# VectorE's routing of an image pair cut into 17 pieces over the following chunks, and its row scaling into five slices

## The diff under test

VectorE's `route` had eight parts, of which the first seven ran from chunk 2 to chunk 5 of the routing pass and the last in chunk 6. It now has 17: two or three in each of the chunks 2 to 6, and the last three in chunk 0 of the next pass (`old` is the pair routed in the pass before). The scaling of the rows by their deviation, one operation over 25 tiles, becomes five over five tiles each, in chunks 3, 4 and 5. TensorE's products for the routing move later within the pass: the counts by expert to the end of chunk 4, the group counts and the expert prefixes to chunk 5, the two pieces of the group prefix to chunk 6. ScalarE's copy that widens the rows moves from chunk 4 to chunk 6. GpSimd's scatters, spread over chunks 0 to 6, are now spread over chunks 1 to 6.

```diff
-        ROUTE_AT = (0, 0, 5, 14, 14, 17, 17, 23, 31)
+        ROUTE_AT = (0, 0, 5, 7, 8, 11, 12, 14, 14, 14, 15, 17, 17, 18, 24, 24, 27, 31)
+        SLICES = 5
# software_pipeline
-                stage(*(pick(k) if ok(k) else None for k in (2, 1, 0, -1)))
+                stage(*(pick(k) if ok(k) else None for k in (2, 1, 0, -1, -2)))
# GpSimd
-                    if sca:
-                        if c == 0:
+                    if sca and c:
+                        if c == 1:
                             wait_apart(pool, s_rr, sca.n + 1)
                             wait_apart(pool, s_rw, sca.n + 1)
                             wait_apart(pool, s_pad, sca.n * 16 + 16)
-                        scatter_tiles(sca, c * TILES // NCH, (c + 1) * TILES // NCH)
+                        scatter_tiles(sca, (c - 1) * TILES // (NCH - 1), c * TILES // (NCH - 1))
# TensorE, after the convolution of a chunk
-                    if rou and c == 4:
-                        pe.wait_ge(s_oh, rou.n + 1)
-                        ... (counts by expert, s_tt)
-                    if rou and c == 5:
-                        pe.wait_ge(s_og, rou.n + 1)
-                        pe.wait_ge(s_pb, rou.n + 1)
-                        ... (group counts, s_t2)
+                    if rou and c == 6:
+                        group_piece(rou, 0)
# TensorE, after the row transposes of a chunk
                     if rou and c == 5:
-                        group_piece(rou, 0)
-                    if rou and c == 4:
+                        pe.wait_ge(s_og, rou.n + 1)
                         pe.wait_ge(s_of, rou.n + 1)
+                        ... (group counts, s_t2)
                         ... (expert prefixes, s_pf)
# TensorE, at the end of a chunk
-                    if rou and c == 5:
+                    if rou and c == 4:
+                        pe.wait_ge(s_oh, rou.n + 1)
+                        ... (counts by expert, s_tt)
+                    if rou and c == 6:
                         group_piece(rou, 1)
# ScalarE
-                    if rou and c == 4:
-                        act.wait_ge(s_sl, rou.n + 1)
+                    if rou and c == 6:
+                        wait(act, s_sl, (rou.n + 1) * SLICES)
                         A(units(rou)[:, :, 2, 0:C], units(rou)[:, :, 0, 0:C], ACT.Copy).then_inc(s_rw, 1)
# VectorE
+            def scale_rows(p, i):
+                k = slice(i * TILES // SLICES, (i + 1) * TILES // SLICES)
+                n = k.stop - k.start
+                both = units(p)[:, k, 0:2, 0:C]
+                V.tensor_tensor(both, both, images(rst[:])[:, k].unsqueeze(3).to_broadcast([P, n, 2, C]),
+                                ALU.mult).then_inc(s_sl, 1)
# VectorE, after the chunk's normalisation
-                    if rou and c == 2:
-                        route(rou, 0)
-                    if rou and c == 6:
-                        route(rou, 7)
+                    if old and c == 0:
+                        route(old, 14)
+                    if rou and c >= 2:
+                        route(rou, {2: 0, 3: 2, 4: 5, 5: 8, 6: 11}[c])
+                    if rou and c == 5:
+                        scale_rows(rou, 4)
# VectorE, after the first prelu of a chunk
-                    if rou and c in (3, 4, 5):
-                        route(rou, {3: 2, 4: 3, 5: 5}[c])
+                    if old and c == 0:
+                        route(old, 15)
+                    if rou and c >= 3:
+                        route(rou, {3: 3, 4: 6, 5: 9, 6: 12}[c])
+                    if rou and c == 4:
+                        scale_rows(rou, 1)
# VectorE, at the end of a chunk, after the row squares
-                    if rou and c == 2:
-                        route(rou, 1)
-                    if rou and c in (4, 5):
-                        route(rou, {4: 4, 5: 6}[c])
+                    if old and c == 0:
+                        route(old, 16)
+                    if rou and c >= 2:
+                        route(rou, {2: 1, 3: 4, 4: 7, 5: 10, 6: 13}[c])
+                    if rou and c in (3, 4):
+                        scale_rows(rou, 0 if c == 3 else 2)
+                    if rou and c == 4:
+                        scale_rows(rou, 3)
```

More of the change, by code:

```diff
@@ L277, in metaformer_kernel @@
         s_pf = sem("prefix_ready")
-        s_pb = sem("prefix_read")
         s_og = sem("group_onehot_ready")
@@ L715, in group_piece, with one_pass @@
                 last.then_inc(s_pq, 1)
-            def one_pass(cen, nor, con, rou):
+            def one_pass(cen, nor, con, rou, old):
                 alone = not (nor or con)
@@ L766, in one_pass @@
                             if second[g] and not before:
-                                wait(pe, s_rr, for_rows.n)
+                                wait(pe, s_pv, for_rows.n * NPIECE)
                             else:
@@ L780, in one_pass @@
                     if rou and c == 5:
-                        group_piece(rou, 0)
-                    if rou and c == 4:
+                        pe.wait_ge(s_og, rou.n + 1)
                         pe.wait_ge(s_of, rou.n + 1)
+                        for k in range(TILES):
+                            last = mm(PRE[0:TILES, TOT2:TOT2 + GROUPS], at_tile[:, TILES - 1 - k:2 * TILES - 1 - k],
+                                      onegroup[:, k, :], start=k == 0, stop=k == TILES - 1)
+                        last.then_inc(s_t2, 1)
                         mm(PRE[:, SUM0:SUM0 + E], ones[0:SLOTS, :], tile_tot[:, :], start=True, stop=True)
@@ L800, in one_pass @@
                            start=c == 0, stop=c == NCH - 1).then_inc(s_vp, 1)
-                    if rou and c == 5:
+                    if rou and c == 4:
+                        pe.wait_ge(s_oh, rou.n + 1)
+                        for e in range(E):
+                            last = mm(PRE[0:SLOTS, TOT0 + e:TOT0 + e + 1], onehot[:, :, e], ones[:, 0:1],
+                                      start=True, stop=True)
+                        last.then_inc(s_tt, 1)
+                    if rou and c == 6:
                         group_piece(rou, 1)
@@ L1099, in route @@
                     op(V.tensor_tensor(shifted[:], logit[:], spread(mx[:]), ALU.subtract), s_sh)
-                    both = units(p)[:, :, 0:2, 0:C]
-                    V.tensor_tensor(both, both, images(rst[:]).unsqueeze(3).to_broadcast([P, TILES, 2, C]), ALU.mult).then_inc(s_sl, 1)
                 if c == 2:
@@ L1107, in route @@
                     op(V.tensor_reduce(imin[:], cand[:], AX.X, ALU.min))
+                if c == 3:
                     op(V.tensor_tensor(onehot[:], over(iota8[:, :], E), spread(imin[:]), ALU.is_equal))
@@ L1111, in route @@
                     op(V.memset(onehot[LAST:P, SLOTS - 1, :], 0.0), s_oh)
+                if c == 4:
                     V.tensor_tensor(smaller[:], imin[:, 0:TILES], imin[:, TILES:SLOTS], ALU.min)
@@ L1116, in route @@
                     op(V.scalar_tensor_tensor(out=group[:], in0=group[:], scalar=-0.5, in1=larger[:], op0=ALU.mult, op1=ALU.add))
+                if c == 5:
                     op(V.tensor_tensor(onegroup[:], iota_group[:, :].unsqueeze(1).to_broadcast([P, TILES, GROUPS]),
@@ L1119, in route @@
                     op(V.memset(onegroup[LAST:P, TILES - 1, :], 0.0), s_og)
+                if c == 6:
                     dve.wait_ge(s_ex, p.n + 1)
@@ L1123, in route @@
                     op(V.reciprocal(prob[:], ssum[:]))
-                if c == 3:
+                if c == 7:
                     dve.wait_ge(s_tt, p.n + 1)
                     op(V.tensor_copy(tile_tot[:, :], PRE[0:SLOTS, TOT0:TOT0 + E]), s_of)
[L1127 to L1133, removed]
+                if c == 8:
                     three = lambda ap: ap.unsqueeze(2).to_broadcast([P, TILES, 3])
@@ L1136, in route @@
                     V.tensor_tensor(units(p)[:, :, :, TOKEN], three(tokf[:, :]), three(swapped[:, :]), ALU.subtract)
+                if c == 9:
+                    dve.wait_ge(s_pf, p.n + 1)
+                    dve.wait_ge(s_t2, p.n + 1)
+                    op(V.tensor_tensor(rowsel[:], PRE[:, 0:SLOTS * E].rearrange("p (s e) -> p s e", e=E),
+                                       over(base[:, :], E), ALU.add))
+                    V.tensor_tensor(base[:, :], base[:, :], PRE[:, SUM0:SUM0 + E], ALU.add)
+                    V.tensor_copy(tile_tot2[FILL_ROW:FILL_ROW + 1, :], fill[FILL_ROW:FILL_ROW + 1, :])
+                    V.tensor_scalar(tile_tot2[OPEN_ROW:KROWS, :], opened[OPEN_ROW:KROWS, :], -float(MID), None, ALU.add)
+                    op(V.tensor_copy(tile_tot2[0:TILES, :], PRE[0:TILES, TOT2:TOT2 + GROUPS]), s_t2c)
@@ new lines, in route, with piece @@
+                if c == 10:
+                    op(V.tensor_tensor(rowsel[:], rowsel[:], onehot[:], ALU.mult))
+                    op(V.tensor_reduce(posn[:], rowsel[:], AX.X, ALU.add))
+                def piece(q):
+                    n, k = PIECES[q], slice(piece_at[q], piece_at[q] + PIECES[q])
```

(69 more changed lines are left out.)

## What the kernel has to compute

```python
x = x + conv_ref(ln_c(x), ...)        # sign(x) conv3x3 sign(w), bn, prelu; sign conv1x1, bn, prelu
t = to_tokens(x)                      # (B, H*W, C)
t = t + ffn_ref(ln_t(t), ...)

def ffn_ref(h, gate_w, gate_b, w1, b1, w2, b2):
    probs = softmax(x @ gate_w + gate_b)
    idx = argmax(probs)
    prb = probs[idx]
    pos = (cumsum(one_hot(idx), axis=0) * one_hot(idx)).sum(-1) - 1
    kept = pos < C                    # C = ceil(1.25 * T / E)
    buf = zeros(E, C, D).at[idx, min(pos, C)].set(x, mode='drop')
    ybuf = relu(buf @ w1 + b1) @ w2 + b2
    return nan_to_num(ybuf[idx, pos] * (prb * kept))
```

## The kernel as it stood

| | |
|---|---|
| time, median of 3 runs | 2190.62 us (2180.64 to 2207.35) |
| the profiled execution, its span | 2197.59 us, 2195.7 us |
| TensorE busy, whole span | 1679.4 us (76%) |
| VectorE busy, whole span | 1515.6 us (69%) |
| ScalarE busy, GpSimd busy | 1098.5 us (50%), 1006.0 us (46%) |
| one steady pass of the first stage | 67.4 us (row scaling of one pair to that of the pair four later: 510.48 to 780.12 us) |
| VectorE busy from 400 to 600 us | 147.97 of 200 us |
| TensorE busy from 400 to 600 us, granted clock | 155.27 of 200 us, 0.85 |

### Profiler output for the unedited kernel

How to read it: one execution, slowest core, us unless ns; L and a number is a source line. 1 busy time by engine, 2 the same in 40 slices (tenths; PEclk the granted TensorE clock), 3 DMA queues, 4 the chain that set the end, 5 groups by cost and what they waited for, 6 DMA issues and landing times.

```text
span 2195.7 us, 39518 instructions
## 1 busy us (share of the span) xinstructions
PE 1679.4 (76%) x10341; PEld 902.0 (41%) x10341; DVE 1515.6 (69%) x3721; ACT 1098.5 (50%) x2610; POOL 1006.0 (46%) x1052
## 2 busy tenths in 40 slices
PE   7988777878779777776414888887878787888885
PEld 1433333333334333333212444554545454555453
DVE  3677777677776777767642666677767776777676
ACT  3755655554555545544312555555545454555442
POOL 2115554544545445454463454554444444444342
PEclk7988889878888788886656998999999999999896
DMA  9238766445554545342225554577777777777677
GB/s 231 57 74 164 157 139 144 127 102 141 133 123 115 93 102 129 89 102 74 78 68 176 146 151 140 162 201 235 229 221 232 224 251 231 227 232 235 213 228 233
DMA packets 302204, 351.62 MB, mean 160 GB/s; under 512 B 48452, under 2 KB 252452, under 8 KB 295940
## 3 DMA queue, kind: packets, MB, share of 16 engines
q1 hardware_dynamic: 260644, 264.23, 45.7%
q0 software_dynamic: 41120, 85.81, 12.5%
q10 hardware_dynamic: 320, 0.33, 0.1%
HBM read 179.70 MB, written 180.01 MB: 164 GB/s over the span
## 4 chain that ended last, share of the span: by engine, by line
PE 33%; DVE 20%; issue 18%; another core or an unknown queue 8%; ACT 6%; DMA 6%; POOL 5%; SPq 3%; ACTq 1%; DVEq 0%; POOLq 0%
PE bank L824 8%; PE bank L834 6%; PE bank L815 4%; PE bank L731 3%; PE bank L842 3%; POOL pairs_by_group L491 3%; DMA X<-weights_by_group 2%; DMA pairs_by_group<-ROWS,idx 2%; PE bank L693 2%; PE bank L799 2%; DVE ROWS L1101 2%; POOL X L485 2%; PE bank L777 2%; PE bank L754 2%
## 5 line engine op out<-in xcount | busy, mean ns | idle before, releaser
L522 POOL DMA_INDIRECT results_by_pair<-X,PAIRNO x462 | 461.9, 1000 | 533.5 <-ACT X L977 413.1
L491 POOL DMA_INDIRECT pairs_by_group<-ROWS,idx x400 | 402.3, 1006 | 115.7 <-issue 107.2
L485 POOL TENSOR_TENSOR X<-Z,X 128x448 f32 (+1 forms) x112 | 126.7, 1132 | 495.0 <-DVE Z L1246 487.8
L824 PE MATMUL bank<-X 64*128 64x256 f32 x1848 | 284.0, 427 | 65.4 <-DVE X L1267 24.7
L972 ACT ACTIVATE X<-bank,X 128x256 f32<-128x256 f32 x693 | 284.5, 473 | 88.9 <-PE bank L824 67.9
L965 ACT ACTIVATE X<-bank 128x256 f32<-128x256 f32 x231 | 89.9, 389 | 376.5 <-remote 210.5
L834 PE MATMUL bank<-X 128*64 128x256 f32 x1848 | 271.5, 418 | 5.2 <-ACT X L982 4.9
L815 PE MATMUL bank<-ident,X 128*64 128x128 f32 x1848 | 159.2, 294 | 150.9 <-DMA X<-weights_by_group 90.8
L915 ACT ACTIVATE N<-Z,cst 128x448 f32 (+1 forms) x112 | 74.6, 666 | 311.9 <-DVE Z L1212 283.6
L731 PE MATMUL bank<-S,WB 128*128 128x448 bf16 x1008 | 229.0, 375 | 0.0
L824 PEld LDWEIGHTS bank<-X 64*128 64x128 f32 x1848 | 177.3, 198 | 119.4 <-issue 109.1
(11 more groups left out here) (209 smaller groups left out, 2832.9 us busy)
## 6 DMA issues: line engine op xcount, KB each, us to landing
X<-weights_by_group SPq DMA_DIRECT2D x231, 258.5 KB
X<-pairs_by_group SPq DMA_DIRECT2D x231, 134.0 KB
pairs_by_group<-PAD SPq DMA_DIRECT2D x15, 1742.0 KB
X<-in_x_dram SPq DMA_DIRECT2D x16, 1568.0 KB
block_output<-X SPq DMA_DIRECT2D x112, 224.0 KB
ROWS<-block_output SPq DMA_DIRECT2D x16, 1568.0 KB
Z<-results_by_pair SPq DMA_DIRECT2D x16, 1568.0 KB
out_dram<-ROWS SPq DMA_DIRECT2D x16, 1568.0 KB
```

The costliest lines, as they stand in the source:

```text
L485: pool.tensor_tensor(X2[:, j * CW:(j + 1) * CW], Z[:, p.z(j * CW)], X[:, p.x(j * CW, CW)], ALU.add).then_inc(s_x2, 1)
L491: pool.indirect_dma_start(rows, bass.IndirectOffsetOnAxis(ap=idx[0:m, p.odd, k:k + 1], axis=0), ROWS[0:m, p.odd, k, :], None).then_inc(s_s ...
L522: pool.indirect_dma_start(done, bass.IndirectOffsetOnAxis(ap=PAIRNO[:, u, j:j + 1], axis=0), RES[:, u, j, :], None,).then_inc(s_back[u], 16)
L824: mm(hidden(q), WR[b, ring, q // 2 * P:(q // 2 + 1) * P], XT[b, ring % 2, :], start=True, stop=True).then_inc(s_h, 1)
```

## Expected

The prediction took the convolution stage's 67.4 us pass, VectorE busy 0.74 of it and otherwise waiting, as the place of change. 7.5 - 5.5 - 1.0 = 1 us gained a pass, over 15 passes, took 2190.6 to about 2175 us (2105 to 2235).

## On the chip

The edit cost 2.1% of the run time.

| | before | after |
|---|---|---|
| median of 10 runs, us | 2191.04 | 2237.26 |
| lowest to highest, us | 2180.25 to 2207.35 | 2223.85 to 2248.78 |
| span of the profiled execution, us | 2195.7 | 2231.5 |
| one steady pass (nine before, six after), us | 67.4 | 72.7 |
| ScalarE's waits for scatters before it writes the row buffer | 18.0 us, 9 times | 124.8 us, 18 times |

The ratio after to before is 1.0206, 95% interval 1.0167 to 1.0245: slower. (A pass is taken here between the starts of VectorE's `RSTD` operation, one a pass: before 357.63 to 963.87 us in nine passes, after 436.78 to 873.03 us in six. The same nine passes take 72.1 us each in the kernel after, 361.17 to 1009.82 us: 42.4 us more than before in these nine passes, and only 3.5 us more in everything ahead of them.)

A forecast was written before the change was run, and what follows sets the result against it.

The forecast's parts named there:

- 7.5 us of VectorE's idle time removed: Convolution stage: spreading the routing removes TensorE's one-hot wait and most of VectorE's following wait, 7.5 us a pass gained.
- 5.5 us lost to a scatter that lands late: ScalarE's row-buffer write: row group 0's last scatter, landing in 7.1 us, comes 5.4 us late; 5.5 us a pass charged.
- 1 us lost to new handovers: Routing: TensorE's late totals, prefixes and second group prefix, plus extra instructions, cost an estimated 1 us a pass.
- the strongest way to the other side: Scatters meet loads, land after 10 us; row-group wait costs 8 us, 6 removed: 2235 us; slower by over 2%: 0.22.

## Afterwards

### Why the prediction was wrong

The prediction said 2175 us (2105 to 2235), a small gain of about 1 us a pass: 7.5 us of VectorE's idle time removed, 5.5 us lost to a scatter that lands late, 1 us lost to new handovers. The measured time was 2237.26 us, 1.0206 of before, and over nine passes a pass grew by 4.7 us, from 67.4 to 72.1 us. All three terms had the right sign; the two losses were too small.

**The main cause is the wait of ScalarE for the scatter of the pair's first row group.** It writes the rows of one pair into the buffer from which the rows of the pair before last are still being scattered. The change starts those scatters one chunk later, and ScalarE's waits rise from 18.0 to 124.8 us over the run. VectorE sums the squares that ScalarE makes right behind that write, and the next pair's routing stands behind the sums, so the wait is on the path: in one pass VectorE idled 10.28 us there. With the first three row groups written through a staging tile, so that ScalarE waits for no scatter, the changed kernel took 2147.46 us, 0.9775 of before, while the same staging left the kernel before at 2190.80 us. With the later scatters alone, and the routing as before, the kernel took 2314.21 us, 1.0516 of before.

**The step that failed most: ScalarE's wait was priced at 5.4 us, 5.5 us a pass on VectorE's path, and was 9.4 us** (65.7 us in 7 waits); staging took 7.2 us off the changed kernel's pass (72.1 to 64.9). That a wait would come, and which, was right. Its size came from one landing of 7.1 us in the kernel before, carried over to a scatter that is issued about 6 us later in the pass. But a landing is no constant of the instruction. The scatter of 7.1 us was issued 2.3 us behind the pass's load of a pair and was through 9.4 us behind it. In the changed kernel the load and the clearing of rows are issued at 588.61 and 589.08 us, the scatter 8.3 us behind the load at 596.87, and it lands after 10.05 us. With load, clearing and weights issued after the third stored chunk of the next pair instead, the scatter landed in 2.5 us and the changed kernel took 2129.77 us, 0.9718 of before. The kernel before had shown a landing of 10.4 us as well, behind a clearing (a scatter issued at 1037.75 us let ScalarE write at 1048.11), so the figure could have been read. The prediction named it as the strongest way to the other side (the scatters meet the loads, land 10 us after issue, 2235 us) and gave slower by over 2% a chance of 0.22. That its 2235 us came so near the result is in part luck: it lost 3 us in each of 15 passes, where the kernel lost 4.7 us in each of nine and 3.5 us in all passes ahead of them.

The Trainium skill's page "DMA: Bandwidth & Descriptors", section "Anatomy of one DMA", gives about 2.0 us fixed, and the bytes at 436 GB/s on top, for a DMA from GpSimd. For 128 rows of 804 bytes that is an estimate of 2.2 us by that page; the landing of 2.5 us with the large transfers moved away is near it. The Trainium skill's page "DMA: Bandwidth & Descriptors", section "Queues, rings and completion order", says that each DMA engine takes turns between its queues, a packet at a time. That the scatter lands later beside another queue's transfers (10.05 us) fits this, though no run here looks at single packets.

**The second step that failed: the new handovers and instructions were put at 1 us a pass,** an estimate that was worked out from no row. In the two staged kernels, where no scatter disturbs the comparison, VectorE waits 3.5 us a pass before it reads the expert prefixes from TensorE, where there was no wait before. That wait goes with a side effect of the slices: the wait was 3.45 to 4.25 us in the 11 passes in which GpSimd's addition of a chunk, ahead of the prefixes on TensorE's path, ran beside two slices and took 2.52 us, and at most 0.8 us in the two in which it took 1.12 us. VectorE's own work grows by 0.9 us: busy 445.7 us of 600 (400 to 1000 us) at 67.1 us a pass makes 49.8 us, 468.3 us at 64.9 us makes 50.7 us.

**The saving was nearly right.** The prediction took 7.5 us of idle time away; in the staged kernels 6.3 us went, at the convolution's sum, the normalisation, the squares and the step of the reciprocal root (3.6 + 1.2 + 0.6 + 0.9). TensorE's wait for the one-hot, 5.9 us a pass before, left the list of waits. Saved 6.3, lost 3.5 and 0.9: that makes 1.9 us, and 2.2 us lie between the two staged passes (67.1 and 64.9). So even without the scatter the spread routing wins only 43.3 us (2190.80 to 2147.46): 2.2 of the 6.3 us a pass that the removed idle time promises. With the 7.2 us of the scatter the terms give a loss of 5.3 us a pass (6.3 - 3.5 - 0.9 - 7.2), against the 4.7 us measured.

What stays open: in what order the chip serves the scatter among the large transfers; how much of the 3.5 us at the prefixes would go if the slices stood elsewhere, since no run moved them; and what the kernel before would gain from the moved transfers. TensorE's granted clock differs too: from 400 to 1000 us its mean, over stretches at 1.2 and at 2.4 GHz, was 0.82 before, 0.81 after, 0.77 with the later scatters alone, and 0.85 and 0.84 in the changed kernel with staging and with the transfers moved. How much of the time comes through the clock was not separated from the waits.

### What to carry to other kernels

Before work is moved later, look at who waits for its end across the next use of the same buffer: with two buffers, a step that slips by one chunk uses up the other engine's slack even where its own engine has room. Price the landing of a small transfer by what large transfers are in flight at its new place, and read the longest landing in the trace too, not one that was just met. Once such a wait shows, look at the order in which the large transfers are issued: here it alone turned 1.0206 into 0.9718. And where one engine's work is cut into new places, look at what the others then run beside it: here the slices slowed GpSimd's addition of a chunk, and the prefixes came late.

### What was not expected of the hardware

The same scatter of 128 rows landed 2.5 us after the start of its issue with no large transfer just ahead of it. Behind a clearing of 1742 KB it was through about 13 us after the clearing's issue, whether it was issued 2.3 us behind it (10.4 us to ScalarE's write) or 8.3 us (5.4 us). Behind a load of 1568 KB and a clearing it was through 18.3 us after the load's issue when it was issued 8.3 us behind it, but 9.4 us after it when it was issued 2.3 us behind (the kernel before: load at 564.51 us, scatter at 566.83, ScalarE's write at 573.96). The two do not mix: 9.3 to 10.3 us in the six passes of the kernel before in which ScalarE waited behind a load, 17.4 to 19.6 us in the 22 passes with the scatters one chunk later.

GpSimd's addition of a chunk, 1.13 us as a rule, took 2.53 us where it began together with two slices of VectorE's row scaling (timeline of the kernel after):

```profile
627.08 1.54 DVE L1207 TENSOR_TENSOR ROWS<-ROWS,rst 128x640 f32<-128x640 f32 x2
...
627.09 2.53 POOL L485 TENSOR_TENSOR X<-Z,X 128x448 f32 x1 [3.50 <-DVE Z L1270]
```

All six additions that ran beside slices from 450 to 900 us took 2.52 to 2.53 us, the 37 others 1.18 us on average; the mean went from 1131 to 1370 ns (47 and 43 additions). The Trainium skill's page "GPSIMD Engine Reference", section "1. Specifications", says that GpSimd shares its interfaces to the on-chip memory with VectorE, with contention where a VectorE instruction has two inputs there. The scaling has two such inputs, and the six additions agree. In the changed kernel with staging VectorE waited 3.45 to 4.25 us before the prefixes in each of the 11 passes with such an addition ahead of them.
